# Attention softmax loop stepped one key tile at a time, with three score banks instead of four

### What is the reference?

```python
q = jnp.concatenate([q_c, q_r], axis=-1)      # 128 + 32
k = jnp.concatenate([k_c, k_r], axis=-1)
scores = jnp.einsum('bhsd,bhtd->bhst', q, k) * scale
attn = jax.nn.softmax(scores, axis=-1)
o = jnp.einsum('bhst,bhtd->bhsd', attn, v_c)
o = o.transpose(0, 2, 1, 3).reshape(b, s, N_HEADS * D_K)
return o @ W_O + b_O
...
x = x + attn(xn) + ffn(xn)
```

### What does the change do?

The loop over key tiles takes one tile at a step: the output and sum matmuls of tile kt-2, then the score matmuls of tile kt. The scores use banks 0, 1 and 5 in turn, and the matmul of `flush_przb` always writes bank 4. The projections of a head use banks 2, 3, 6 and 7 in turn. Before them `flush_przb` is always called, and the projections wait for its product.

```diff
-                h_, qb_, qg_, ob_, zb_, rectok = pend
+                h_, qb_, qg_, ob_, rectok = pend
                 w.wait("tensor", "vS", rectok)
-                w.do("tensor", lambda t, zb2=zb_: t.matmul(bank(zb2)[:, :], S["onesr"][:], rzv,
-                                                           start=True, stop=True), inc="tS")
+                w.wait("tensor", "vS", tok.get("przb_cp"))
+                w.do("tensor", lambda t: t.matmul(bank(4)[:, :], S["onesr"][:], rzv,
+                                                  start=True, stop=True), inc="tS")
...
             for h in range(H):
                 pidx = 0
                 w.wait("tensor", "sS", tok["r_done_s"])
-                flushed = tok.get("pend") is not None and tok["pend"][2] % 2 == 0
-                if flushed:
-                    flush_przb()
-                w.wait("tensor", "vS", max(tok.get(("oev_v", h * N5 - 2), 0),
-                                           tok.get("stt_prev_v", 0),
-                                           tok.get("oev_last", 0) if flushed else 0))
+                flush_przb()
+                w.wait("tensor", "vS", max(tok.get("oev_last", 0),
+                                           tok.get("stt_prev_v", 0)))
...
-                        b = 2 + pidx % 2
-                        prev = tok.get(("pj", h, pidx - 2))
+                        b = (2, 3, 6, 7)[pidx % 4]
+                        prev = tok.get(("pj", h, pidx - 4))
...
-                    for t_ in range(NT // 2 + 2):
-                        k1, k0 = 2 * t_ - 3, 2 * t_ - 2
-                        if k0 >= 0:
-                            w.wait("tensor", "sS", tok[("exp_s", h, qb, min(k0, NT - 1))])
+                    for kt in range(NT + 2):
+                        ko = kt - 2
+                        if ko >= 0:
+                            w.wait("tensor", "sS", tok[("exp_s", h, qb, ko)])
...
-                        for ko in (k1, k0):
-                            if 0 <= ko < NT:
-                                w.do("tensor", ... L774 matmul of tile ko)
-                                w.do("tensor", ... L778 matmul of tile ko)
-                        for kt in (2 * t_, 2 * t_ + 1):
-                            if kt >= NT:
-                                continue
-                            b = (0, 1, 4, 5)[kt % 4]
+                        if ko >= 0:
+                            w.do("tensor", ... L774 matmul of tile ko)
+                            w.do("tensor", ... L778 matmul of tile ko)
+                        if kt < NT:
+                            b = (0, 1, 5)[kt % 3]
...
-                        if t_ == 3:
+                        if kt == 5:
                             flush_przb()
```

More of the change, by code:

```diff
@@ L672, in flush_przb @@
                     return
-                h_, qb_, qg_, ob_, zb_, rectok = pend
+                h_, qb_, qg_, ob_, rectok = pend
                 w.wait("tensor", "vS", rectok)
-                w.do("tensor", lambda t, zb2=zb_: t.matmul(bank(zb2)[:, :], S["onesr"][:], rzv,
-                                                           start=True, stop=True), inc="tS")
+                w.wait("tensor", "vS", tok.get("przb_cp"))
+                w.do("tensor", lambda t: t.matmul(bank(4)[:, :], S["onesr"][:], rzv,
+                                                  start=True, stop=True), inc="tS")
                 tkp = w.tok("tS")
                 w.wait("vector", "tS", tkp)
-                w.do("vector", lambda v, zb2=zb_: v.tensor_copy(rzbv, bank(zb2)[:, :]), inc="vS")
+                w.do("vector", lambda v: v.tensor_copy(rzbv, bank(4)[:, :]), inc="vS")
                 tok["przb_cp"] = w.tok("vS")
@@ L763, in walk @@
                     w.wait("tensor", "sS", tok[("proj_done", h)][3])
-                    for t_ in range(NT // 2 + 2):
-                        k1, k0 = 2 * t_ - 3, 2 * t_ - 2
-                        if k0 >= 0:
-                            w.wait("tensor", "sS", tok[("exp_s", h, qb, min(k0, NT - 1))])
-                        if t_ == 0:
+                    for kt in range(NT + 2):
+                        ko = kt - 2
+                        if ko >= 0:
+                            w.wait("tensor", "sS", tok[("exp_s", h, qb, ko)])
+                        if kt == 0:
                             w.wait("tensor", "vS", tok.get(("oev_v", qg - 2),
@@ L771, in walk @@
                             w.wait("tensor", "sS", tok.get("exp_prev_last"))
-                        for ko in (k1, k0):
-                            if 0 <= ko < NT:
[L774 to L781, removed]
-                        for kt in (2 * t_, 2 * t_ + 1):
-                            if kt >= NT:
-                                continue
-                            b = (0, 1, 4, 5)[kt % 4]
+                        if ko >= 0:
+                            w.do("tensor", lambda t, kt_=ko, ob_=ob: t.matmul(
+                                bank(ob_)[:, :], v_h[:, kt_, :], Ebuf[:, kt_ % 3, :],
+                                start=(kt_ == 0), stop=(kt_ == NT - 1)),
+                                inc="tS" if ko == NT - 1 else None)
+                            w.do("tensor", lambda t, kt_=ko, zb_=zb: t.matmul(
+                                bank(zb_)[:, :], S["onesm"][:], Ebuf[:, kt_ % 3, :],
+                                start=(kt_ == 0), stop=(kt_ == NT - 1)),
+                                inc="tS" if ko == NT - 1 else None)
+                        if kt < NT:
+                            b = (0, 1, 5)[kt % 3]
                             w.do("tensor", lambda t, kt_=kt, b_=b, qb_=qb: t.matmul(
@@ L806, in walk @@
                         rzv, pb[0:1, zb_ * 512:(zb_ + 1) * 512]), inc="vS")
-                    tok["pend"] = (h, qb, qg, ob, zb, w.tok("vS"))
+                    tok["pend"] = (h, qb, qg, ob, w.tok("vS"))
             flush_przb()
```

### What does the profiler show before the change?

The page is one execution under the profiler, slowest core; times in us unless marked ns, Lnnn a source line. Parts: engine busy times, 40 slices in busy tenths (PEclk is TensorE's granted clock), DMA queues, the critical chain, the costliest instruction groups (busy, mean ns, idle before and its releaser), DMA issues.

```text
span 4004.7 us, 43473 instructions; the slowest of 8 cores (3971.0 to 4004.7 us)
## 1 busy us (share of the span) xinstructions
PE 3630.8 (91%) x15210; PEld 1479.4 (37%) x15210; DVE 829.8 (21%) x1274; ACT 744.0 (19%) x1211; POOL 726.7 (18%) x1038
## 2 busy tenths in 40 slices
PE   3599999999999999888888888999999999999997
PEld 1244444444344444222222222344444444444443
DVE  3321121212111121222222222212121211212121
ACT  2320101101010110344444443010110101011010
POOL 1022222222222222000000000022222222222221
PEclk8699999999999999877888898999999999999999
DMA  4178878787787978200000000297878788796876
GB/s 74 34 75 108 96 91 109 79 117 69 107 85 102 105 81 114 34 1 0 1 1 0 1 1 0 59 101 86 111 77 116 69 111 91 94 113 74 120 68 132
DMA packets 618327, 290.66 MB, mean 73 GB/s; under 512 B 547324, under 2 KB 547357, under 8 KB 618118
## 3 DMA queue, kind: packets, MB, share of 16 engines
q0 software_dynamic: 610624, 271.03, 57.8%
q1 hardware_dynamic: 7494, 16.86, 1.2%
HBM read 550.39 MB, written 8.39 MB: 140 GB/s over the span
## 4 chain that ended last, share of the span: by engine, by line
PE 81%; DVE 5%; ACT 5%; DMA 4%; issue 3%; POOL 0%; DVEq 0%; ACTq 0%; SPq 0%; POOLq 0%
PE psum L625 21%; PE psum L557 21%; PE psum L565 21%; PE psum L774 4%; DMA s_areaC<-wexp 3%; DVE s_resid L647 3%; PE psum L778 3%; PE psum L790 3%; PE psum L786 3%; ACT s_areaB L796 3%; PE psum L821 2%; PE psum L675 1%; PE psum L358 1%; ACT s_areaB L725 1%; ACT s_areaB L718 1%
## 5 line engine op out<-in xcount | busy, mean ns | idle before, releaser
L625 PE MATMUL psum<-s_areaC,s_areaA 128*128 128x512 bf16 x4096 | 942.7, 391 | 105.8 <-DVE s_resid L647 73.8
L557 PE MATMUL psum<-s_xnT,s_wgbuf 128*128 128x512 bf16 x4096 | 969.1, 379 | 20.5 <-DVE s_resid L647 16.4
L565 PE MATMUL psum<-s_xnT,s_wpbuf 128*128 128x512 bf16 x4096 | 967.6, 379 | 0.0
L576 ACT ACTIVATE s_areaB<-psum 128x512 bf16<-128x512 f32 x512 | 305.9, 597 | 2463.7 <-PE psum L557 2463.4
L521 POOL DMA_DIRECT2D s_wgbuf<-wg x256 | 224.6, 877 | 2348.4 <-PE psum L557 2277.3
L625 PEld LDWEIGHTS psum<-s_areaC,s_areaA 128*128 128x128 bf16 x4096 | 406.8, 100 | 639.0 <-issue 191.0
L583 DVE TENSOR_TENSOR s_areaA<-s_areaB,psum 128x512 bf16<-128x512 bf16 x512 | 352.0, 688 | 1353.2 <-PE psum L565 1347.4
L557 PEld LDWEIGHTS psum<-s_xnT,s_wgbuf 128*128 128x128 bf16 x4096 | 399.4, 98 | 507.7 <-issue 30.1
L565 PEld LDWEIGHTS psum<-s_xnT,s_wpbuf 128*128 128x128 bf16 x4096 | 400.8, 98 | 483.4 <-issue 0.3
L606 POOL DMA_DIRECT2D s_areaC<-wexp x512 | 271.9, 539 | 680.1 <-PE psum L625 678.4
L796 ACT ACTIVATE s_areaB<-psum 128x512 bf16<-128x512 f32 x512 | 305.7, 597 | 479.9 <-PE psum L790 458.9
(11 more groups left out here) (113 smaller groups left out, 704.2 us busy)
## 6 DMA issues: line engine op xcount, KB each, us to landing
s_areaC<-wexp POOLq DMA_DIRECT2D x512, 256.0 KB, 6.9
s_wgbuf<-wg POOLq DMA_DIRECT2D x256, 256.0 KB, 4.7
s_wpbuf<-wp POOLq DMA_DIRECT2D x256, 256.0 KB, 5.6
s_resid<-x SPq DMA_DIRECT2D x16, 512.0 KB, 4.3
y<-s_resid SPq DMA_DIRECT2D x2, 4096.0 KB, 11.7
s_areaC<-wo_attn POOLq DMA_DIRECT2D x1, 2048.0 KB, 14.9
s_wcat<-wdq POOLq DMA_DIRECT2D x1, 64.0 KB, 4.6
s_wcat<-wdkv POOLq DMA_DIRECT2D x1, 64.0 KB, 4.5
```

The lines of the kernel that those rows point to most:

```text
L557: w.do("tensor", lambda t, c_=c, tb_=tb, tt2_=tt2, gs_=gs, b_=gb: t.matmul(bank(b_)[:, :], S["wgbuf"].ap()[:, gs_, c_, :], S["xnT"].ap()[: ...
L565: w.do("tensor", lambda t, c_=c, tb_=tb, tt2_=tt2, gs_=gs, b_=pbk: t.matmul(bank(b_)[:, :], S["wpbuf"].ap()[:, gs_, c_, :], S["xnT"].ap()[ ...
L576: w.do("scalar", lambda s, b_=gb, sl_=gp_count % 2: s.activation(out=Ebuf[:, sl_, :], in_=bank(b_)[:, :], func=AF.Relu), inc="sS")
L625: w.do("tensor", lambda t, f_=f, dh_=dh, tt_=tt, bk_=bk, ws_=ws, tb_=tb: t.matmul(bank(bk_)[:, :], hbuf[:, f_, tt_ * 128:(tt_ + 1) * 128], ...
```

### What were the times without the change?

| what | value |
|---|---|
| time, median of 3 runs | 4017.98 us (4003.89 to 4542.86) |
| the profiled execution's own time | 4006.26 us |
| its span, slowest core | 4004.7 us (the cores: 3971.0 to 4004.7) |
| PE busy (TensorE matmul) | 3630.8 us, 91% of the span |
| ACT (ScalarE), DVE (VectorE) busy | 744.0 us (19%), 829.8 us (21%) |
| share of the lines L774, L778, L786, L790 in the chain that ended last | 4%, 3%, 3%, 3% |
| mean granted clock, slowest core | 0.937 |
| granted clock, 1700 to 1800, 1800 to 1900, 1900 to 2000 us | 0.80, 0.76, 0.88 |
| granted clock, 1720 to 1728, 1736 to 1744, 1744 to 1752, 1776 to 1784 us | 1.00, 0.50, 0.50, 1.00 |
| copy L679 and product L681, mean of one | 691 ns, 692 ns |

### What happened to the run time?

The edit saved 1.3% of the run time.

The changed kernel takes 3956.42 us (median of 8 runs), the kernel before 4015.49 us (median of 10 runs); the ratio is 0.987 with a 95% interval of 0.9847 to 0.9893. The profiled execution took 3953.77 us with a span of 3952.2 us on its slowest core (before: 4006.26 and 4004.7 us). The mean span of the 8 cores fell from 3984.2 to 3938.8 us.

The account below looks back on a forecast made before the run. TensorE was taken to set the pace of the attention. Of 78 us saved about 60 remain after the waits that stay; less 20 us for head starts, net some 40 us, giving 3972 us, range 3935 to 4010.

Parts of the forecast that it names:

- The saving of a pair: Attention at full clock: a pair of key tiles takes 2.14 us instead of 2.55; 190 waiting pairs save 78 us.
- The waits that stay: Each block still waits at its first and last exponential, about 0.4 and 0.6 us, leaving about 60 us saved.
- The head start: At 7 head starts TensorE waits 6.7 us before the projections; about 3 us lost a head, 20 us in all.
- The strongest counter-argument: Idle ahead of the projections could lengthen each half-clock stretch by 15 us, costing 45 us and giving 4025 us.

Follow-up runs that it names:

- the variant with a fourth slot: Against the kernel before: pairs and four score banks kept, output and sum matmuls one tile later, a fourth slot for exponentials; ratio 0.9823.

### Why was the prediction right?

The prediction was 3972 us, 1.1% below before, within a range of 3935 to 4010. Measured were 3956.42 us, 1.3% below. The mechanism was as forecast; of the two terms of the sum, 60 us saved and 20 us lost, the second came out at half its size in this kernel.

The main cause of the gain is the removed wait for the exponential. At full clock TensorE waited at the end of nearly every pair of key tiles, because its wait for the even tile's exponential stood after only two more matmuls, the scores of the odd tile, and ahead of two that didn't need it, the output and sum matmuls of the tile before. With one tile a step each wait stands right ahead of the matmul that needs it, and four matmuls lie between the scores and the wait, which is as long as the exponential's way of 1.28 us; inside a block the engine stops only at the first and the last tile. A pair's time fell from 2.55 to 2.14 us and a block of 512 queries inside a head from 21.19 to 19.32 us; over the 24 such blocks that is 45.0 us of the 45.4 us by which the mean core became faster in the profiled executions (50.7 us on average over eight executions each). With the new loop alone, and the old head start, the blocks took the same 19.32 us, and the kernel 0.9859 of the time before. With the old pairs kept and only the output matmuls moved one tile later, a pair took 2.15 us and the kernel 0.9823 of the time before: it is the distance from the scores to the wait, not the order and not the number of banks. The prediction called the matmul that starts 1.28 us after its L790 the even tile's output matmul; it is the odd tile's, held up by the same wait, so the size came out right but the simplest remedy, to move the wait by two matmuls, wasn't seen. No run tried it.

**The saving of a pair.** Forecast was a period of 1.07 us a tile and 0.41 us saved in each of 190 waiting pairs, 78 us. The trace shows 1.07 us and 2.14 us a pair exactly. Of the 190 waits 168 lie in the 24 blocks inside heads, 7 in each; the eighth is hidden behind the spreading matmul, which runs between the score matmuls and the wait. So 24 of the 66 pairs that don't wait run at full clock; the prediction had all 66 at half clock.

**The waits that stay.** Forecast were 0.4 us at the first exponential of a block and 0.6 at the last; the trace shows 0.42 and 0.62. Check against the block: 7 times 0.415 is 2.91 us saved, less 1.04 left, is 1.87 us, and 21.19 less 19.32 is 1.87. The prediction wrote about 60 us for what is left of its 78 over 24 blocks; its own figures give 54 (78 less 24 times 1.0). The loop alone measured 54.8 us less from first to last reciprocal, of which 45.0 inside heads and 9.8 in the stretches over a head's end, where the clock also has a say.

**The head start.** Forecast was a loss of 6.7 us of wait, less 2 us for the spreading matmul, less 2 us from the projections, about 3 us a head, 20 us in all. The chain from the last sum matmul to the first projection, the spreading matmul included, came out at 7.64 us in the timeline, and the projections gave 1.25 us back. Put alone into the kernel before, the new head start cost 29.9 us in the attention and made the kernel 1.0041 times as long; added to the new loop it cost 10.4 us. The forecast of 20 lies between, so that the sum came out near is in part luck. This is the term that was mis-sized: it was taken as a fixed price, but it differs between the two loops, and the rows below show that the time at half clock behind it differs too.

**The clock.** The strongest counter-argument was that an idle of 6.7 us ahead of the projections lengthens each half-clock stretch by 15 us and eats the gain. It did not come about: with the head start put alone into the kernel before, the time at half clock rose by 21 us in all, 3 a head, and with the new loop it fell. The windows of the changed kernel around one head's end (PE, PEld, DVE, ACT, POOL busy us, then the granted clock):

```profile
1704.00:1712.00 8.00, 8.00 (x31) 2.45 (x30) 0.00 (x0) 4.18 (x7) 0.00 (x0) 1.00 0.00 0
1712.00:1720.00 8.00, 2.54 (x5) 0.42 (x4) 4.12 (x3) 0.60 (x1) 0.00 (x0) 0.84 0.01 3
1720.00:1728.00 8.00, 5.97 (x12) 1.20 (x12) 0.61 (x1) 5.76 (x9) 0.00 (x0) 0.50 0.00 0
1728.00:1736.00 8.00, 4.16 (x17) 1.59 (x16) 4.38 (x15) 2.44 (x4) 0.00 (x0) 0.50 0.00 1
1736.00:1744.00 8.00, 7.51 (x20) 1.75 (x20) 0.29 (x1) 2.98 (x5) 0.00 (x0) 0.67 0.00 0
1744.00:1752.00 8.00, 8.00 (x31) 2.44 (x30) 0.00 (x0) 4.29 (x8) 0.00 (x0) 1.00 0.00 0
```

The clock falls at about 1717.4 us, as the wait for the reciprocal ends (a mean of 0.84 over 8 us is 2.6 us at 0.50; the spreading matmul starts at 1717.17), stays at 0.50 through the projections and is back at 1.00 about 5 us after the dense matmuls begin at 1736.49 us. In the kernel before it could stay low for much longer after they had begun. These are windows of the slowest core of before; its dense matmuls begin at 1743.39 us:

```profile
1728.00:1736.00 8.00, 4.59 (x11) 0.93 (x10) 2.00 (x1) 7.05 (x11) 0.00 (x0) 0.75 0.00 0
1736.00:1744.00 8.00, 4.38 (x17) 1.69 (x17) 4.67 (x16) 0.21 (x1) 0.00 (x0) 0.50 0.00 1
1744.00:1752.00 8.00, 8.00 (x17) 1.63 (x17) 0.00 (x0) 2.88 (x5) 0.00 (x0) 0.50 0.00 0
...
1768.00:1776.00 8.00, 7.83 (x22) 1.97 (x21) 0.73 (x1) 2.51 (x5) 0.00 (x0) 0.69 0.00 0
```

Summed over the attention, a core spent 238 us at half clock before and 211 after the change (means of 8 cores, from the granted clock in windows of 5 us between 1640 and 2560 us). The stretch over a head's end falls apart like this, in us, as means over 7 heads and 8 cores:

| kernel | last reciprocal to first projection eviction | to the first exponential | to the next reciprocal | sum | at half clock in the attention |
|---|---|---|---|---|---|
| before | 0.30 | 17.85 | 26.37 | 44.5 | 238 |
| changed | 8.02 | 16.42 | 20.16 | 44.6 | 211 |
| the new loop alone | 0.30 | 17.85 | 24.96 | 43.1 | 225 |
| the new head start alone | 7.79 | 16.42 | 24.58 | 48.8 | 259 |
| pairs kept, one tile later | 0.30 | 17.85 | 24.80 | 43.0 | 228 |

The head start adds 7.7 us and the four banks give 1.4 back. The next block then gives 6.2 back (26.37 to 20.16). Of that, 1 to 2 us are the spreading matmul, which has left this block (in the kernel before it held TensorE up for 1.05 us at full clock and 2.0 us at half), and up to 1.87 us are the loop; the rest is less time at half clock. If the two parts didn't touch each other, they would add up: 54.8 less 29.9 would be 24.9 us gained in the attention, but 44.4 were. Of the missing 19.5 us, half-clock time explains an estimated 12 to 15: the parts by themselves change it by -13 and +21 us, both together by -27, which is 35 less than their sum, and a microsecond at half clock costs 0.44 of one against a pair of 2.14 us (2.14 / 3.85) and 0.34 against the old pair of 2.55. The size of the missing part is itself not firm. By the mean core spans of all executions (3989.5 before, 3929.0 with the loop alone, 4008.9 with the head start alone, 3938.8 with both) it is 9.6 us, and by the three ratios 0.3% of the time, which isn't clear of their intervals. Why this combination brings the clock back sooner is not settled. Within one kernel the low stretches are of unequal length, with the same work in them: 20 to 48 us before and with the loop alone, 27 to 47 with the head start alone, 24 to 38 with both (in windows of 1 us). A luckier timing of the head ends is possible; no run here tells that from a real effect of the two together.

**The metric.** The slowest core fell by 52.5 us in the profiled executions, the mean core by 45.4. The cores lay 33.7 us apart before (3971.0 to 4004.7) and lie 32.3 apart now (3919.9 to 3952.2), though in the attention they have drawn together: from the first to the last reciprocal they took 808.7 to 831.5 us before and 774.9 to 780.6 after. So most of what parts the cores lies outside the attention. Before, the core with the longest attention (831.5 us, 10 above the mean) happened to be the slowest of all as well, and this makes the 52.5 larger than the 45.4.

### What carries over to other kernels?

When TensorE waits for another engine in every round, measure the way there and back (from the score matmul to the matmul that waits for its exponential, 1.28 us here) and count the engine's own work that lies between the first and the wait; the wait goes away when that work is as long, whether by a finer step or by one more buffer and a larger distance. Look first at what stands right behind the wait: if it doesn't need what is waited for, as the odd tile's two matmuls here, the wait stands too early, and moving it may do the same (not run here). Look for the ends of a loop as well: the first and the last tile keep their waits, 1.04 us a block here, and the variant with a fourth slot removed most of it, at 18.54 us a block against 19.32. A serial chain placed at a stage boundary (reciprocal, spreading matmul, copy, product: 7.6 us) cost more than the same chain hidden inside the next block, although it let the projections use four banks: put alone into the kernel before, it made the attention 29.9 us longer.

### What did the runs show of the hardware that was not expected?

- The clock falls in the projections without any long idle: in the kernel before, PE's waits there were 0.2 to 0.8 us each, PE was busy 4.59 of 8 us in the window from 1728 to 1736 us, and the granted clock of that window is already 0.75, so it fell at about 1732 us, 6 us after the first projection. The Trainium skill, "TensorE: Matmul & The Clock Gate", section "HAM oscillation — how this bites in real kernels", tells of a clock that falls in long waits for DMA; no such gap is here. Its section "A second HAM failure mode: psum-queue depth-cycling" tells of frequent small ones in a loop that cycles through banks, and that fits this trace: projections on two banks with a wait before nearly every matmul. Whether the banks have a part in it no run tells.
- It comes back late. After the kernel before had begun its dense matmuls at 1743.39 us, PE was busy all of the time and still ran at 0.50 until about 1773 us, 30 us later; at the head's end of the changed kernel shown above the same took 5 us. Both are ends of a head with the same kind of work, and within the kernel before alone the low stretches last 20 to 48 us.
- A matmul with 32 rows between full-height ones costs about 0.1 us on either side: starts lie 0.31 to 0.32 us apart instead of 0.22, in both orders and in all kernels run. At half clock the same steps take 0.53 to 0.57 us instead of 0.40 to 0.43. This makes some 0.2 us a tile, and was not changed here.
